# First attention: rest keys mixed by four 32-row, 64-column products per group, both pairs in one slot

## The chip, the cores and the metric

The kernel runs on one core of one Trainium2 chip. The metric is the device time of one execution in microseconds (us), the median of the runs shown.

## The reference

Four sequences of 512 tokens (width 128) go through four sub-layers, each added to the stream after a layer norm: a cross attention, a mixture of 16 experts and a shared one, a second cross attention, and a mixture of 8 experts. Only the first cross attention matters here. It has 16 heads of 64, and 154 context keys per sequence: 150 ordinary keys and 4 image keys with a softmax of their own.

```python
out = _attention(q_in, k_in, v_in)          # softmax over 150 keys
out_ipa = _attention(q_in, ipa_k, ipa_v)    # softmax over 4 keys
out = out + IPA_SCALE * out_ipa
return out @ Wo + bo + _lora(out, o_down, o_up, o_alpha)
```

## The kernel before, in words

The first attention passes over the four sequences b. Within a sequence the heads come in 4 groups g of 4 heads, and a group in 4 slots i. Scores of 128 queries by 150 keys go to PSUM banks 0 to 3 (`score`, L1078); VectorE takes the negated maxima (`scan`, L782), ScalarE the exponentials with their sums (L666), VectorE the reciprocals of a pair of heads (`recip`, L810), GpSimd normalises (L537, L539). Of the 150 keys the first 128 of each head stay in `probs`; the other 22 and the 4 image keys are kept in `rests`, 32 columns for each head, so that the four heads of a group fill 128 columns.

One group later TensorE turns the probabilities so that keys lie on the partitions (`turn_head`, L1104, through the two banks `turn`), and VectorE copies them out (`turn_out`, L812, copy at L816): `probs_t` for the 128 keys of each head, `probs_rt` for the rests, where head h of the group has partitions 32h to 32h+31. Then the values are mixed, two heads (a pair) in one PSUM bank, head 0 of the pair in partitions 0 to 63 and head 1 in 64 to 127. These are the events P. Event `Pg.p` stands in group g of the schedule and mixes pair p of the group two before (`(g + 2) % 4`), so P2 and P3 mix groups 0 and 1 of the same sequence, P0 and P1 groups 2 and 3 of the sequence before. Before the change a P issues two products of 128 rows by 64 columns (L1033) and one of 128 rows by 128 columns (L1035). `v_rem` holds, for each pair, the values of the rest keys of its two heads and zeros in the rows of the other pair, so that one full product over all of `probs_rt` gives both heads.

The other events of a slot are small pieces of work that share the same two PSUM banks, `work` (banks 6 and 7), taken in turn in the order in which the events are listed (`uses_of`, L112): K makes the keys of the next group (TensorE L1041, ScalarE L631, VectorE difference L738), IM the scores of the image keys (shift on VectorE L790), V0, V1 and VR the values (L1051, L1055), WO the output projection (L1062), XN and XT turned normalised tokens, GT and GTT the router's logits and their turn (L1072), CT the turned routing weights (difference on VectorE L748). TensorE waits for a bank's `work_free` before it writes it, and ScalarE and VectorE free it after reading. The mixed values leave by ScalarE (L628).

The order is written out by hand in `layer0_slots`: in a slot TensorE issues the scores of the next slot, then the slot's P events, then the turn of one head of the previous group (with the rests in the last slot), then the other events. ScalarE does the exponentials of the slot, then its share of the slot's events. VectorE, in a slot, does `scan`, in the third slot `recip` of pair 0 (in the first, that of pair 1 of the group before), then the copies of the turned probabilities and the events of the slot before; the routing (`routing`, L751, up to L774) is VectorE's share of GTT, and the layer norms of the tokens (L691 to L703) are put between. Each engine runs its list strictly in order. `post` is set for sequences 1 to 3 (they also finish the sequence before), `nxt` for 0 to 2. Behind the loop the last two groups are mixed by `LAYER0_END`.

Of the kernel before, what the change touches and what calls it, by code (L numbers as in the profile page):

```python
# [33 lines left out]
P = 128  # L34
D = 128
BATCH, SEQ = 4, 512
# [9 lines left out]
RPAD = 32  # L46
# [3 lines left out]
HEADS, DH = 16, 64  # L50
# [39 lines left out]
def layer0_slots(post, nxt):  # L90

    return {
        (0, 0): ["P0.0", "IM"] * post, (0, 1): ["P0.1"] * post + ["K1.0"], (0, 2): ["K1.1"], (0, 3): [],
        (1, 0): ["P1.0"] if post else ["IM"], (1, 1): ["P1.1"] * post + ["K2.0"], (1, 2): ["K2.1", "V0", "V1"],
        (1, 3): ["VR"] + ["WO"] * post,  # L100
        (2, 0): ["P2.0"], (2, 1): ["P2.1", "K3.0"], (2, 2): ["K3.1"] + ["XN"] * post, (2, 3): ["GT"] * post,
        (3, 0): ["P3.0"] + ["K4.0"] * nxt + ["GTT"] * post, (3, 1): ["P3.1"] + ["K4.1"] * nxt,
        (3, 2): ["XT"] * nxt, (3, 3): ["CT"] * post,
    }

# [6 lines left out]
def uses_of(events, alternate=99):  # L112

    at, counts, splits = {}, [0, 0], 0
    for n, event in enumerate(events):
        bank = n % 2 if n < alternate else 1
        counts[bank] += 1
        splits += event[0] in "KX" or event == "CT"  # L120
        at[event] = (bank, counts[bank], splits)
    return at, counts, splits
# [32 lines left out]
def program(nc, a, out):  # L155
    stack = ExitStack()

    def sem(name):
        return stack.enter_context(nc.semaphore(name))

    def sb(where, name, shape, dtype=F32):
        return where.enter_context(nc.sbuf_tensor(name, shape, dtype))

    with stack:
# [39 lines left out]
        with ExitStack() as l0:  # L204
# [6 lines left out]
            v_rem = sb(l0, "v_rem", [P, GROUPS, 2, 2, DH])  # L211
# [5 lines left out]
            probs_rt = sb(l0, "probs_rt", [P, SEQ])  # L217
# [92 lines left out]
        work = [psum[:, 6 + n, :] for n in range(2)]  # L310
# [45 lines left out]
        work_ready = [sem(f"work_ready{n}") for n in range(2)]  # L356
# [78 lines left out]
        FIRST_USES, END_USES = uses_of(LAYER0_FIRST), uses_of(LAYER0_END, LAYER0_END.index("WO") + 1)  # L435
# [27 lines left out]
        def place(event):  # L463

            return int(event[1]) % GROUPS, int(event[3])
# [454 lines left out]
        def attention0_tensor(pe):  # L920
# [9 lines left out]
            for n, (name, width) in enumerate((("q", D), ("k", CD))):  # L930
                for half in range(2):
                    for c in range(4):
                        rows = slice(P * (4 * half + c), P * (4 * half + c) + P)
                        last = nc.tensor.matmul(psum[:, 2 * n + half, width * c:width * c + width], up[name][:, rows], down[name][:],
                                                start=True, stop=True)
# [4 lines left out]
            for half in range(2):  # L940
                for i in range(GH):
                    for odd in range(2):
                        rows, p = slice(DH * odd, DH * odd + DH), GH * half + i
                        last = nc.tensor.matmul(psum[0:CD, 2 * half + odd, D * i:D * i + D], wk_t[rows, p, :], wq_t[rows, p, :],
                                                start=True, stop=True)
# [44 lines left out]
            def use(event, b, uses, before):  # L990

                at = uses[0]
                bank, n, _ = at[event]
                kind, dst = event[0], work[bank]


                needed = [0, 0]
                needed[bank] = n - 1

                def done(other):  # L1000
                    other_bank, m, _ = at[other]
                    needed[other_bank] = max(needed[other_bank], m)


                if kind == "P":
                    g, p = place(event)
                    pe.wait_ge(turned_out, 20 * b + (5 * int(event[1]) - 5))
                    if event == "P2.0":
                        for v in ("V0", "V1", "VR"):
                            done(v)  # L1010
                elif event == "V0":
                    pe.wait_ge(ctx_ready, b + 1)
                elif event == "WO":
                    done("P1.1")
                elif event == "XN":
                    pe.wait_ge(xn_out_ready, b)
                elif event == "XT":
                    pe.wait_ge(xn_in_ready, 1 if uses is FIRST_USES else b + 2)
                elif event == "GT":
                    done("XN")  # L1020
                elif event == "GTT":
                    done("GT")
                elif event == "CT":
                    pe.wait_ge(routed, b)
                for k, m in enumerate(needed):
                    if (m or k == bank) and not (isinstance(before[k], int) and before[k] + m == 0):
                        pe.wait_ge(work_free[k], before[k] + m)

                if kind == "P":
                    group = (g + 2) % 4  # L1030
                    for h in range(2):
                        head = GH * group + 2 * p + h
                        nc.tensor.matmul(dst[DH * h:DH * h + DH, :], v_main[:, DH * head:DH * head + DH], probs_t[:, 2 * p + h, :],  # L1033
                                         start=True, stop=False)
                    last = nc.tensor.matmul(dst, v_rem[:, group, p, :, :].rearrange("p h d -> p (h d)"), probs_rt[:],  # L1035
                                            start=False, stop=True)
                elif kind == "K":
                    g, p = place(event)
                    chunk = b + 1 if event[1] == "4" else b
                    for h in range(2):  # L1040
                        last = nc.tensor.matmul(  # L1041
                            dst[:, ORG * h:ORG * h + ORG], wqk[:, GH * g + 2 * p + h, :],
                            ctx_all[:, bass.ds(chunk, 1), C_KEY:C_KEY + ORG].rearrange("p a n -> p (a n)"), start=True, stop=True)
                elif event == "IM":
                    for t in range(NT):
                        last = split_product(dst[:, HEADS * IPA * t:HEADS * IPA * t + HEADS * IPA],
                                             [x[:, P * t:P * t + P] for x in xt_cur],
                                             [k[:, bass.ds(b, 1), :, :].rearrange("p a h j -> p (a h j)") for k in k_img])
                elif event in ("V0", "V1"):
                    half = int(event[1]) * 512  # L1050
                    last = nc.tensor.matmul(dst, ctx_cur[:, 0:MAIN], wv[:, half:half + 512], start=True, stop=True)  # L1051
                elif event == "VR":
                    for i in range(GH):
                        for n_w, (w, cols) in enumerate(((wv, C_REG), (wv_img, C_IPA))):
                            last = nc.tensor.matmul(  # L1055
                                dst[RPAD * i:RPAD * i + RPAD, 0:GROUPS * DH], ctx_cur[:, cols:cols + RPAD],
                                w[:].rearrange("p (g i d) -> p g i d", g=GROUPS, i=GH)[:, :, i, :],
                                start=n_w == 0, stop=n_w == 1)
                elif event == "WO":
                    for t in range(NT):  # L1060
                        for c in range(PAIRS):
                            last = nc.tensor.matmul(dst[:, D * t:D * t + D], mixed_t[:, c, P * t:P * t + P], wo[:, c, :],  # L1062
                                                    start=c == 0, stop=c == PAIRS - 1)
                elif event in ("XN", "XT"):
                    xn = xn_out if event == "XN" else xn_in
                    for t in range(NT):
                        last = nc.tensor.transpose(dst[:, P * t:P * t + P], xn[:, t, :], ident[:])
                elif event == "GT":
                    last = split_product(dst, [w[:] for w in gate_pad], [row(x, b - 1) for x in xt_b])
                elif event == "GTT":  # L1070
                    for t in range(NT):
                        last = nc.tensor.transpose(dst[:, P * t:P * t + P], gate_rows[:, P * t:P * t + P], ident[:])  # L1072
                elif event == "CT":
                    for t in range(NT):
                        last = nc.tensor.transpose(dst[0:E0, P * t:P * t + P], route[3][:, t, :], ident[:])
                last.then_inc(work_ready[bank], 1)
# [65 lines left out]
            chunks(pe, body)  # L1142
            before = uses_before(BATCH)
            for i in range(GH + 1):
                if i < 2:
                    use(f"P0.{i}", BATCH, END_USES, before)
                turn_head(BATCH - 1, GROUPS - 1, i)
            for event in LAYER0_END[2:5]:
                use(event, BATCH, END_USES, before)
# [1308 lines left out]
```

## Time and profile before

| | |
|---|---|
| median of 3 runs | 900.47 us (899.37 to 900.5) |
| profiled execution | 898.91 us, span 897.10 us |
| TensorE busy | 89% of the span |
| VectorE busy | 67% |
| ScalarE busy | 61% |
| GpSimd busy | 51% |

An instruction of the profile has a start and a duration in us, its engine (PE is TensorE, PEld its weight loads, DVE VectorE, ACT ScalarE, POOL GpSimd, SP the DMA queue's engine), its line in the kernel, and what it writes and reads. Where its engine sat idle before it, brackets say for how long and what ended the wait. Products overlap: a product's duration includes the way through the array after its last column has entered, so starts tell more than durations.

### The profile page before, as it was taken

The numbers are of one execution on the slowest core, as the hardware profiler recorded it, in microseconds if no ns is written. First come the engines' busy times: TensorE is split into PE (matmuls) and PEld (weight loads), VectorE is DVE, ScalarE is ACT, GpSimd is POOL, SyncE is SP. The second block draws the span as 40 slices with busy tenths as digits, with TensorE's granted clock in tenths as the row PEclk, the third lists the DMA queues.
The fourth block names the chain that finished last, engine by engine and source line by source line (L and its number), as shares of the span: only waits on it lengthen the run. The fifth ranks groups of instructions, "written<-read, shape, count | busy, mean of one in ns | idle before, by whom it ended". The sixth has DMA issues, their size and how long they took to land.

```text
span 897.1 us, 14792 instructions
## 1 busy us (share of the span) xinstructions
PE 799.4 (89%) x4205; PEld 599.0 (67%) x4205; DVE 602.5 (67%) x1459; ACT 547.0 (61%) x1669; POOL 455.2 (51%) x565
## 2 busy tenths in 40 slices
PE   8999899898989989999987887878877788999997
PEld 6876577676756667777766555555645556878785
DVE  2666657677473777676756777677747988656665
ACT  1376656656553664444458675857656667878785
POOL 1344343535344865565577674755544433545453
PEclk9789999999999999999995999999899999999999
DMA  9400000000000004000000000000000000000000
GB/s 221 163 1 1 1 1 0 0 0 1 1 1 26 12 1 188 1 0 0 0 0 1 1 2 0 0 0 1 1 1 1 0 1 0 1 12 0 12 1 23
DMA packets 9366, 15.29 MB, mean 17 GB/s; under 512 B 1536, under 2 KB 7936, under 8 KB 8928
## 3 DMA queue, kind: packets, MB, share of 16 engines
q1 hardware_dynamic: 7280, 11.44, 3.9%
q10 hardware_dynamic: 2032, 3.20, 1.5%
q8 instruction: 25, 0.41, 0.2%
q14 instruction: 29, 0.24, 0.1%
HBM read 13.59 MB, written 1.05 MB: 16 GB/s over the span
## 4 chain that ended last, share of the span: by engine, by line
PE 26%; DVE 9%; POOL 8%; issue 7%; ACT 4%; POOLq 0%; DVEq 0%; ACTq 0%
PE psum L486 3%; PE psum L487 3%; PE psum L488 3%; POOL probs L1500 3%; PE psum L1990 3%; PE psum L1991 3%; PE psum L1992 3%; POOL h_lo L1341 2%; ACT probs L1626 2%; DVE below L2234 1%; PE psum L1863 1%; DVE neg_max L1705 1%; PE psum L1873 1%; PE psum L1875 1%; DVE probs_t L1716 1%
## 5 line engine op out<-in xcount | busy, mean ns | idle before, releaser
L1626 ACT ACTIVATE probs<-psum,neg_max 128x154 f32<-128x154 f32 x256 | 97.0, 406 | 43.0 <-DVE neg_max L1705 42.9
L1341 POOL TENSOR_TENSOR h_lo<-h,h_hi 128x512 fp32r<-128x512 f32 x68 | 88.0, 1294 | 62.1 <-ACT h_hi L1290 61.7
L2095 ACT ACTIVATE act<-psum,b_cols 128x512 f32<-128x512 f32 x128 | 87.9, 687 | 35.0 <-PE psum L488 30.2
L666 ACT ACTIVATE probs<-psum,neg_max 128x150 f32<-128x150 f32 x256 | 95.1, 393 | 11.1 <-DVE neg_max L782 8.2
L2164 POOL TENSOR_TENSOR h_lo<-h,h_hi 128x512 fp32r<-128x512 f32 x48 | 62.6, 1304 | 75.8 <-ACT h_hi L2105 75.8
L2273 DVE TENSOR_TENSOR h<-act,psum 128x512 f32<-128x512 f32 x96 | 65.7, 685 | 39.6 <-PE psum L2012 32.2
L1310 ACT ACTIVATE silu<-psum 128x512 f32<-128x512 f32 x68 | 40.6, 597 | 72.9 <-PE psum L488 72.5
L1410 DVE TENSOR_TENSOR gated<-silu,psum 128x512 f32<-128x512 f32 x68 | 46.6, 685 | 39.9 <-PE psum L488 36.3
L537 POOL TENSOR_TENSOR rests<-probs,rden 128x88 f32<-128x88 f32 x64 | 21.5, 336 | 100.6 <-DVE rden L810 100.6
L2105 ACT ACTIVATE h_hi<-h 128x512 fp32r<-128x512 f32 x96 | 60.2, 628 | 15.4 <-DVE h L2273 15.3
L539 POOL TENSOR_TENSOR probs<-probs,rden 128x512 f32<-128x512 f32 x64 | 66.7, 1042 | 0.0
L1500 POOL TENSOR_TENSOR probs<-probs,rden 128x512 f32<-128x512 f32 x64 | 66.7, 1042 | 0.0
L816 DVE COPY probs_t<-psum 128x512 f32<-128x512 f32 x64 | 43.3, 679 | 34.7 <-PE psum L1115 34.3
L628 ACT ACTIVATE mixed_t<-psum 128x512 f32<-128x512 f32 x32 | 19.1, 597 | 72.6 <-PE psum L1035 72.5
L1705 DVE TENSOR_REDUCE neg_max<-psum 128x2 f32<-128x308 f32 x128 | 54.8, 474 | 6.9 <-PE psum L1850 6.6
L1850 PE MATMUL psum<-keys,q 128*128 128x154 f32 (+1 forms) x256 | 49.8, 315 | 9.2 <-ACT probs L1626 7.2
L1499 POOL TENSOR_TENSOR rests<-probs,rden 128x104 f32<-128x104 f32 x64 | 23.1, 361 | 68.0 <-DVE rden L1710 67.6
L782 DVE TENSOR_REDUCE neg_max<-psum 128x2 f32<-128x300 f32 x128 | 53.5, 460 | 5.8 <-PE psum L488 5.6
L1626 ACT ACTIVATION_READ_ACCUMULATOR probs<-psum,neg_max 128x1 f32 x256 | 56.9, 222 | 0.0
L1990 PE MATMUL psum<-h_hi,w2s_hi 128*128 128x512 f32 x128 | 52.4, 409 | 3.4 <-POOL h_lo L2164 3.4
L1716 DVE COPY probs_t<-psum 128x512 f32<-128x512 f32 x64 | 42.9, 675 | 18.0 <-PE psum L1863 17.8
L666 ACT ACTIVATION_READ_ACCUMULATOR probs<-psum,neg_max 128x1 f32 x256 | 54.7, 213 | 0.0
(280 smaller groups left out, 2370.3 us busy)
## 6 DMA issues: line engine op xcount, KB each, us to landing
raw<-in_w SPq DMA_DIRECT2D x2, 2048.0 KB, 9.7
raw<-in_w SPq DMA_DIRECT2D x1, 3264.0 KB, 12.9
x_tok<-in_x SPq DMA_DIRECT2D x4, 256.0 KB, 14.8
out<-x_tok SPq DMA_DIRECT2D x4, 256.0 KB, 2.3
wq_t<-in_wq_t ACTq DMA_DIRECT2D x1, 512.0 KB, 3.9
wo<-in_wo ACTq DMA_DIRECT2D x1, 512.0 KB, 13.9
ctx_all<-in_ctx ACTq DMA_DIRECT2D x1, 425.2 KB, 14.5
wk_t<-in_wk_t ACTq DMA_DIRECT2D x1, 384.0 KB, 7.4
```

What stands on the lines that cost most here:

```text
L539: nc.gpsimd.tensor_tensor(rows[:, :, 0:MAIN], rows[:, :, 0:MAIN], r.to_broadcast([P, NT, MAIN]), ALU.mult)\
L666: last = nc.scalar.activation(probs[g % 2][:, head, t, :], scores0[t][:, h, :], ACT.Exp, bias=neg_max[g % 2][:, head, t:t + 1], accum_out= ...
L782: nc.vector.tensor_reduce(neg_max[g % 2][:, pair, t], scores0[t], AX.X, ALU.max, negate=True)\
L1341: nc.gpsimd.tensor_tensor(h0_lo[e % 2][:], h0[e % 2][:], h0_hi[e % 2][:].bitcast(F32), ALU.subtract)\
L1500: nc.gpsimd.tensor_tensor(rows[:, :, 0:MAIN], rows[:, :, 0:MAIN], r.to_broadcast([P, NT, MAIN]), ALU.mult)\
L1626: last = nc.scalar.activation(probs1[g % 2][:, i, t, :], scores[i % 2][:, t, 0:CTX], ACT.Exp, bias=neg_max[g % 2][:, i, t:t + 1], accum_ou ...
L1705: nc.vector.tensor_reduce(neg_max[g % 2][:, i, t], scores[i % 2][:, t, 0:CTX], AX.X, ALU.max, negate=True)\
L1990: nc.tensor.matmul(dst, w[0], h, start=start, stop=False)
L2095: nc.scalar.activation(act1[u % 4][:], up1[u % 4], ACT.Gelu_apprx_tanh, bias=b1_cols[:, u:u + 1]).then_inc(gelu_done, 1)
L2105: nc.scalar.activation(h1_hi[u % 4][:], src[:], ACT.Copy).then_inc(h1_hi_done, 1)
L2164: engine.tensor_tensor(h1_lo[u % 4][:], src[u % 4][:], h1_hi[u % 4][:].bitcast(F32), ALU.subtract)\
L2273: nc.vector.tensor_tensor(h1[u % 4][:], act1[u % 4][:], spread[e % 2], ALU.mult).then_inc(h1_done, 1)
```

## The change

Both P events of a group stand in its first slot. Each issues its two products of 128 rows by 64 columns as before, into its own bank; the rest keys of all four heads then follow in a row, one product of 32 rows by 64 columns for each head, pair 0 into its bank and pair 1 into the other. Each bank is announced after its second small product. At the end of the first attention P0.0 and P0.1 likewise come before the first turn. Which of the two banks an event gets follows from the order, so it changes for some events.

```diff
-        (0, 0): ["P0.0", "IM"] * post, (0, 1): ["P0.1"] * post + ["K1.0"], (0, 2): ["K1.1"], (0, 3): [],
-        (1, 0): ["P1.0"] if post else ["IM"], (1, 1): ["P1.1"] * post + ["K2.0"], (1, 2): ["K2.1", "V0", "V1"],
+        (0, 0): ["P0.0", "P0.1", "IM"] * post, (0, 1): ["K1.0"], (0, 2): ["K1.1"], (0, 3): [],
+        (1, 0): ["P1.0", "P1.1"] if post else ["IM"], (1, 1): ["K2.0"], (1, 2): ["K2.1", "V0", "V1"],
         (1, 3): ["VR"] + ["WO"] * post,
-        (2, 0): ["P2.0"], (2, 1): ["P2.1", "K3.0"], (2, 2): ["K3.1"] + ["XN"] * post, (2, 3): ["GT"] * post,
-        (3, 0): ["P3.0"] + ["K4.0"] * nxt + ["GTT"] * post, (3, 1): ["P3.1"] + ["K4.1"] * nxt,
+        (2, 0): ["P2.0", "P2.1"], (2, 1): ["K3.0"], (2, 2): ["K3.1"] + ["XN"] * post, (2, 3): ["GT"] * post,
+        (3, 0): ["P3.0", "P3.1"] + ["K4.0"] * nxt + ["GTT"] * post, (3, 1): ["K4.1"] * nxt,
...
-                    last = nc.tensor.matmul(dst, v_rem[:, group, p, :, :].rearrange("p h d -> p (h d)"), probs_rt[:],
-                                            start=False, stop=True)
+                    if p == 1:
+
+                        for pair in range(2):
+                            held = at[f"P{g}.{pair}"][0]
+                            for h in range(2):
+                                rows = slice(RPAD * (2 * pair + h), RPAD * (2 * pair + h) + RPAD)
+                                last = nc.tensor.matmul(work[held][DH * h:DH * h + DH, :], v_rem[rows, group, pair, h, :],
+                                                        probs_rt[rows, :], start=False, stop=True)
+                            last.then_inc(work_ready[held], 1)
+                    return
...
-                if i < 2:
-                    use(f"P0.{i}", BATCH, END_USES, before)
+                if i == 0:
+                    for p in range(2):
+                        use(f"P0.{p}", BATCH, END_USES, before)
```

## Rows read from the trace of the kernel before

**Rows 1.** The page, part 1: busy time, share of the span, instructions.

```profile
PE 799.4 (89%) x4205; PEld 599.0 (67%) x4205; DVE 602.5 (67%) x1459; ACT 547.0 (61%) x1669; POOL 455.2 (51%) x565
```

**Rows 2.** Busy time by stretch, one pass: engines, granted clock, DMA share, GB/s.

```profile
182.20:242.80 60.60, 57.91 (x373) 42.48 (x372) 39.99 (x115) 36.66 (x155) 25.16 (x50) 1.00 0.00 1
```

**Rows 3.** Line L1033: idle time of its engine before it, us, times, by releaser.

```profile
  DVE probs_rt L816: 15.8, 15
```

**Rows 4.** Timeline of TensorE, 102.4 to 104.6, one mixing step, in short stretches.

```profile
102.52 0.65 PE L1033 MATMUL psum<-probs_t,v_main 128*64 128x512 f32 x2
...
103.00 0.60 PE L1033 MATMUL psum<-probs_t,v_main 128*64 128x512 f32 x2
...
103.53 1.12 PE L1035 MATMUL psum<-probs_rt,v_rem 128*128 128x512 f32 x2
...
104.49 0.60 PE L1115 MATMUL psum<-ident,probs 128*128 128x128 f32 x4
```

**Rows 5.** Lines L934 and L944 of the preparation: products in one row strip, in two.

```profile
L934 PE MATMUL psum<-q_down_t,q_up x16: 270/270/372, 10.3 to 12.1; 32*128 32x128 f32 x16
...
L944 PE MATMUL psum<-wq_t,wk_t x32: 269/269/347, 16.8 to 18.5; 64*96 64x128 f32 x32
```

**Rows 6.** Timelines of PE, ACT and DVE, 161 to 171, the interval with P1.

```profile
161.08 1.08 PE L1033 MATMUL psum<-probs_t,v_main 128*64 128x512 f32 x4 [1.69 <-DVE probs_rt L816]
...
163.25 0.60 ACT L628 ACTIVATE mixed_t<-psum 128x512 f32<-128x512 f32 x1 [2.24 <-PE psum L1035]
...
165.35 0.20 DVE L810 RECIPROCAL rden<-den 128x8 f32<-128x8 f32 x1 [0.22 <-ACT probs L666]
167.01 0.69 DVE L816 COPY probs_t<-psum 128x512 f32<-128x512 f32 x1 [1.46 <-PE psum L1115]
...
169.76 0.47 DVE L738 TENSOR_TENSOR k_st<-psum,k_st 128x300 fp32r<-128x300 f32 x1
...
170.28 1.12 PE L1051 MATMUL psum<-wv,ctx_cur 96*128 96x512 f32 x2 [0.15 <-DVE k_st L738]
```

**Rows 7.** Timeline of DVE, 185 to 187, the interval with P2.

```profile
185.46 1.11 DVE L703 TENSOR_SCALAR xn_out<-x_tok,moments,rstd_out 128x128 f32 x4
```

**Rows 8.** Timeline, 194.4 to 208.6, the interval with P3 up to the next P0.

```profile
194.54 1.08 PE L1033 MATMUL psum<-probs_t,v_main 128*64 128x512 f32 x4
...
197.46 0.62 PE L1072 MATMUL psum<-ident,gate_rows 128*128 128x128 f32 x4
...
198.12 0.23 ACT L642 ACTIVATE route<-psum 128x64 f32<-128x64 f32 x1
...
198.50 0.19 DVE L754 TENSOR_SCALAR route<-route 128x64 f32<-128x64 f32 x1
...
201.85 0.84 DVE L782 TENSOR_REDUCE neg_max<-psum 128x2 f32<-128x300 f32 x2
...
205.00 0.68 DVE L741 TENSOR_TENSOR xt_cur<-psum,xt_cur 128x512 fp32r<-128x512 f32 x1
...
207.90 1.08 PE L1033 MATMUL psum<-probs_t,v_main 128*64 128x512 f32 x4
```

**Rows 9.** Timelines of PE and DVE, 146 to 155, the interval with P0.

```profile
146.28 1.08 PE L1033 MATMUL psum<-probs_t,v_main 128*64 128x512 f32 x4
...
148.61 0.28 PE L486 MATMUL psum<-k_img,xt_cur 128*128 x1
...
154.53 0.47 DVE L738 TENSOR_TENSOR k_st<-psum,k_st 128x300 fp32r<-128x300 f32 x1 [0.28 <-ACT k_st L631]
```

**Rows 10.** Timelines of PE and ACT, 267 to 281, the end of the first attention.

```profile
271.62 1.04 PE L1115 MATMUL psum<-ident,probs 128*128 128x128 f32 x8
...
275.04 1.08 PE L1033 MATMUL psum<-probs_t,v_main 128*64 128x512 f32 x4 [0.78 <-DVE probs_rt L816]
...
279.27 0.60 ACT L628 ACTIVATE mixed_t<-psum 128x512 f32<-128x512 f32 x1 [1.47 <-PE psum L1035]
...
280.02 7.38 PE L1062 MATMUL psum<-wo,mixed_t 128*128 128x128 f32 x64 [0.78 <-ACT mixed_t L628]
```

## The prediction

> **What bounds the kernel now.** I read the engine totals first, then the stage of the change, then one mixing step instruction by instruction, then the chains from one mixing step to the next. TensorE is busy for most of the span [rows 1]; in the first attention, one pass over a sequence takes 60.6 us with TensorE busy for 57.9 of them, at the full granted clock [rows 2]. That looks like a TensorE bound, but a busy mark covers the modelled tail of each product. The mixing lines say more [rows 3]: before 15 mixing steps, 15.8 us in all, TensorE sat idle until VectorE had copied the last turned probabilities (probs_rt) out of PSUM. So at nearly every group border about 1 us is lost to the chain ScalarE exponentials, VectorE reciprocal, VectorE copies. TensorE is nearly full, and yet the end of each group is released by other engines. What TensorE saves only counts where it shortens that chain too.
>
> **One mixing step.** Fp32 products come as two passes of 512 columns. The two heads of a pair lie in different column halves: both first passes start together at 102.52, both second ones at 103.00; the rest product follows at 103.53 and the next work at 104.49 [rows 4]. From this I take: loading 64 columns of weights 0.05, a pass 0.43, two passes 0.85, changing to the next array shape 0.10 (103.00 + 0.43 = 103.43 against 103.53), loading 128 columns 0.11 (0.96 − 0.85). A pair is 0.05 + 0.85 + 0.10 + 0.96, about 1.97 us; a group has two.
>
> **The change, part by part.** (1) Two full rest products per group go, 2 × 0.96. (2) Four products of 32 rows × 64 columns come, in different row strips, writing two banks. No row has this shape. Nearest for row strips: the preparation's 64-row products at L944 alternate between two row halves and two banks, 32 instructions from 16.8 to 18.5, 0.055 each, where L934, all in one row strip, needs 10.3 to 12.1 for 16, 0.115 each [rows 5]. So row strips ran side by side there, and column halves do so in rows 4. Bounds: all four at once 0.85, all one after another 4 × 0.85 = 3.4. I take all at once, by rows 4 and 5, with some 0.02 of staggered starts. (3) Both pairs move into the group's first slot. The block is then 0.05 + 0.85 + 0.85 + 0.10 + 0.05 + 0.85 + 0.02 = 2.8 us, plus 0.2 for changing back to full weights, 3.0 against 3.9: about 1.0 per group, 16 groups, 16 us of TensorE time. No DMA moves and VectorE and GpSimd get no new instruction. The weight loads of the second pair lie under the first pair's passes.
>
> **What the move costs.** The bank of pair 0 is now announced only when the whole block is done, so its ScalarE copy starts later; behind that copy, in order, stand the second copy, the next exponentials and the keys' copy. TensorE's turn of head 0 stands behind 2.8 instead of 1.97, and VectorE waits for it with all that is queued behind. And with both pairs side by side the two PSUM banks swap for what follows in the slot: the next events now need the banks of this very block. I work out four typical intervals from the start s of a mixing step; all 16 are one of them or the end.
>
> *Interval with P1* [rows 6]. Now: copy at s + 2.17 (so 0.20 behind the products), reciprocal, when the exponentials are done, s + 4.27, VectorE's copy of turned head 1 at s + 5.93 (late, for TensorE has the second pair in front), last key difference 169.76 to 170.23, and that releases the second value product at 170.28. Then: block ends s + 2.8, copies at s + 3.0 and s + 3.6; copy to reciprocal is 2.10 now and 2.70 with a second copy, so reciprocal s + 5.7, turned head 1 at s + 5.8. The wait for TensorE is gone, the wait for the reciprocal has taken its place. Of the 0.83 saved per pair little is left: 0.1 at that copy, up to 0.5 at the key difference right behind it. I take 0.4, with 0 to 0.9 as bounds (0.9 is the whole TensorE saving).
>
> *Interval with P2* [rows 7]. The 1.1 us of output normalisation on VectorE stands behind the copy of turned head 0, so it starts 1.0 later, and VectorE then runs without a gap up to the next P. I take 0.2 gained; −0.3 to 0.9.
>
> *Interval with P3* [rows 8]. Here the routing of the tokens hangs on GTT: turn, ScalarE exponential, then 3.4 us of VectorE work (198.50 to 201.85), and behind it VectorE runs on without a gap until the difference of the next xt_cur at 205.00, which releases the next pass's scores. Now GTT starts at s + 2.92. Then: copy of pair 0 ends s + 3.6, K4.0 gets its bank 0.15 later (s + 3.75; at the end WO follows its last copy by as much, 279.27 + 0.60 to 280.02 [rows 10]); copy of pair 1 ends s + 4.2, GTT gets that bank at s + 4.35. So GTT and the routing start 1.4 later, and nothing in between absorbs it: VectorE is the chain. **Loss 1.4**, 0.5 to 1.7 as bounds. In the three passes where post is set; sequence 0 has no routing and I give its interval with P3 a gain.
>
> *Interval with P0* [rows 9]. IM follows 2.33 behind s now; then it needs pair 0's bank, s + 3.75. VectorE's image shift is 1.4 later, but the second pair no longer stands ahead of K1.0, so the key difference of 154.53 moves to about 154.0: 0.5 gained, 0 to 0.9.
>
> *The end* [rows 10]. The turns that begin at 271.62 begin 1.1 earlier, of which VectorE's five copies leave 0.8; from P1 to WO it is 4.98 now (275.04 to 280.02) and 2.8 + 0.2 + 1.2 + 0.15 = 4.35 then, 0.6. Together 1.4.
>
> **Sum.** Sequence 0 has two intervals (P2, P3) at 0.5: 1.0. P0 3 × 0.5 = 1.5, P1 3 × 0.4 = 1.2, P2 3 × 0.2 = 0.6, P3 3 × −1.4 = −4.2, end 1.4. Total 1.5 us gained out of 16 us that TensorE saves. The profiled execution took 898.91 (span 897.10), so 897.4; the median of the runs is 900.47, 1.56 above it, so **899.0**.
>
> **Rivals.** *A, the TensorE saving arrives.* If TensorE is the bound after all, 16 × 1.0 comes off: 884.5, half of it 892. For it: 57.9 of 60.6 busy. Against: 15 idle waits for probs_rt, and the P3 loss, which TensorE's speed does not touch. 0.20 for 884 to 893.
>
> *B, slower: the four products run two at a time.* Heads 0 and 1 come from different row strips and write the same bank; in rows 5 the row halves wrote different banks, so no row shows this. If such a pair has to take turns, each block is two rounds, 0.85 longer; the block is on the chain of every interval above, 16 × 0.85 = 13.6, so 912.6; it decides as soon as the block measures 3.6 or more. One after another it would be 16 × 2.56 = 41, so 940. Against: two column halves share a bank in rows 4 without taking turns. 0.13. The Trainium skill, TensorEngine Tiling (Array Packing), section Gotcha 1: PSUM Pressure, states "Different row tiles cannot access same PSUM bank simultaneously"; by that rule this rival would be the outcome, by the rows alone the forecast.
>
> *C, slower with the products all at once.* ScalarE's second copy and the later reciprocal push every interval by 0.3 instead of pulling it: 16 × 0.3 on top of the P3 losses, about 904. 0.14.
>
> **How the numbers follow.** Forecast 0.53, A 0.20, B 0.13, C 0.14. A measurement of this kernel can tell about 0.2% from no change, 1.8 us: 898.7 to 902.3. The forecast lies at that edge; with its bounds it runs from 896 to 902, so I split it 0.20 faster, 0.29 same, 0.04 slower. Faster 0.20 + 0.20 = 0.40, same 0.29, slower 0.04 + 0.13 + 0.14 = 0.31. The range 890 to 907 holds the forecast, C and the near part of A; it leaves out B and the rest of A.
>
> **What the changed profile would show.** Right: in the new line's group the eight passes of one block start in two bunches of four, 0.43 apart; a block ends 2.8 after its start; GTT starts about 4.3 behind P3, the routing 1.4 later than now; ScalarE's wait for mixing products is longer at the first copy and gone at the second; TensorE's busy time in a pass falls by about 4 us with the pass's length nearly unchanged, and idle time before mixing steps grows. Wrong: a block of 3.6 or more (B); a pass shorter by over 2 us, with no idle growth before the mixing steps (A); P3 intervals not longer than 13.4 us (the routing's delay is absorbed).

## The result, and the profile after

The changed kernel takes 905.32 us (median of 7 runs, 903.24 to 908.91) against 900.47: a ratio of 1.006, with a 95% interval of 1.0035 to 1.0084. It is slower by 0.6%, where 899.0 had been forecast; the time lies inside the range, but on the other side of the kernel before. The profiled execution is a long one (908.91, span 907.1), so lengths inside the first attention are compared here, not whole spans.

The block does what was forecast. One block of the changed kernel on TensorE's timeline:

```profile
60.90 1.94 PE L1033 MATMUL psum<-probs_t,v_main 128*64 128x512 f32 x8 [0.75 <-ACT v_rem L650]
62.77 1.09 PE L1041 MATMUL psum<-probs_rt,v_rem 32*64 32x512 f32 x8
63.79 0.44 PE L1123 MATMUL psum<-ident,probs 128*128 128x128 f32 x2
```

and the same line in a stretch cut at 62.9, which shows how many of its passes have begun by then:

```profile
62.77 0.66 PE L1041 MATMUL psum<-probs_rt,v_rem 32*64 32x512 f32 x4
```

From 60.90 to 63.79 it is 2.89 us with the change back to full weights, where two pairs took 2 × 1.97 [rows 4]. The first passes of all four heads start within 0.13 us: four row strips run together, two of them into each bank.

Where the time went is seen by cutting the first attention at the first product of each group's mixing (from the starts of line L1033; "end" is from END's P0 to the first product of the mixture). All in us, sequences in order; the columns e1 to e4 are the experiments below, each from its own profile:

| interval from | before | changed | e1 | e2 | e3 | e4 |
|---|---|---|---|---|---|---|
| P2 + P3, sequence 0 | 23.7 | 22.1 | 22.1 | 22.0 | 23.7 | 23.9 |
| P0 | 14.8, 14.8, 13.7 | 14.3, 14.3, 13.1 | 14.3, 14.3, 13.0 | 14.3, 14.3, 13.0 | 14.8, 14.8, 13.7 | 14.9, 14.9, 13.9 |
| P1 | 22.8, 21.2, 21.2 | 21.9, 21.9, 20.5 | 20.5, 23.1, 20.4 | 22.1, 20.5, 20.5 | 22.8, 21.2, 21.2 | 21.2, 21.2, 21.2 |
| P2 | 12.3, 12.3, 12.2 | 11.5, 11.5, 11.5 | 11.5, 11.5, 11.5 | 12.7, 12.7, 12.7 | 13.5, 13.5, 13.4 | 12.6, 12.6, 12.6 |
| P3 | 13.6, 13.4, 12.2 | **17.2, 17.0, 14.4** | 15.0, 14.8, 14.4 | 11.8, 11.8, 10.3 | 12.1, 12.0, 10.6 | 15.6, 17.6, 15.1 |
| end | 20.0 | 21.3 | 20.1 | 18.6 | 20.0 | 23.2 |

Ten of the fifteen stretches between two mixing steps, the two of sequence 0 among them, got shorter, by 0.5 to 1.0; the three with P3 got 9.4 us longer together, the end 1.3, and the second P1 0.7. (A P1 interval of 21.8 or more begins with a stretch at half clock; all kernels but e4 show one or two, the kernel before in its first P1: see the last section.)

The second P3 interval, 195.67 to 212.66, answers to [rows 8]. TensorE's timeline, changed kernel:

```profile
195.67 1.94 PE L1033 MATMUL psum<-probs_t,v_main 128*64 128x512 f32 x8
...
199.41 0.77 PE L1049 MATMUL psum<-ctx_all,wqk 96*128 x4 [0.20 <-ACT mixed_t L628]
200.02 0.60 PE L1080 MATMUL psum<-ident,gate_rows 128*128 128x128 f32 x4
...
200.60 0.30 PE L487 MATMUL psum<-k_st,xt_cur 128*128 128x300 f32 x1
200.74 0.30 PE L488 MATMUL psum<-k_st,xt_cur 128*128 128x300 f32 x1
...
203.51 0.60 PE L1075 MATMUL psum<-ident,xn_in 128*128 128x128 f32 x4
206.04 1.09 PE L1123 MATMUL psum<-ident,probs 128*128 128x128 f32 x4 [1.93 <-DVE probs_t L816]
207.77 1.11 PE L1123 MATMUL psum<-ident,rests 128*128 128x128 f32 x4 [0.63 <-DVE probs_t L816]
...
209.78 0.45 PE L487 MATMUL psum<-k_st,xt_cur 128*128 128x300 f32 x1
210.03 0.45 PE L488 MATMUL psum<-k_st,xt_cur 128*128 128x300 f32 x1
...
212.66 1.19 PE L1033 MATMUL psum<-probs_t,v_main 128*64 128x512 f32 x4
```

VectorE's timeline, same stretch:

```profile
201.06 0.18 DVE L754 TENSOR_SCALAR route<-route 128x64 f32<-128x64 f32 x1
...
204.41 0.84 DVE L782 TENSOR_REDUCE neg_max<-psum 128x2 f32<-128x300 f32 x2
...
207.56 0.68 DVE L741 TENSOR_TENSOR xt_cur<-psum,xt_cur 128x512 fp32r<-128x512 f32 x1
```

Busy time by stretch, columns as in [rows 2] (the granted clock is the third from the end):

```profile
195.67:203.95 8.28, 8.08 (x56) 5.57 (x56) 5.01 (x25) 3.62 (x13) 2.17 (x7) 1.00 0.00 0
203.95:206.04 2.09, 0.16 (x3) 0.01 (x1) 2.02 (x8) 1.14 (x7) 0.61 (x2) 1.00 0.00 0
206.40:212.60 6.20, 5.57 (x24) 4.62 (x22) 5.10 (x11) 3.43 (x16) 1.93 (x4) 0.50 0.00 0
```

Three steps make up the 3.6 us. The routing starts 5.39 behind P3 (201.06 − 195.67) instead of 3.96 [rows 8]: 1.43 late. VectorE's run from there to the difference of xt_cur is 6.50 long in both kernels, so the delay passes on whole. But from that difference to the next P0 it is 5.10 instead of 2.90 (205.00 to 207.90 [rows 8]): 2.20 more, and no instruction has been added there. TensorE had issued all it could by 203.95 and then did next to nothing for 2.1 us; from 206.4 to 212.6 its clock stands at 0.50, the 1.2 GHz level. Score products that start 0.14 apart at full clock (200.60, 200.74) start 0.25 apart there (209.78, 210.03). 1.43 + 2.20 = 3.63, the measured 16.99 − 13.36.

### The profile page after: what moved, and what is told of

Its sections match the earlier page's. It is cut to its first block, busy times and chain, and to the rows that moved or that the text cites. A ratio compares the mean times of both kernels' runs of the same rounds, so it can differ in the third digit from the quotient of the medians.

```text
span 907.1 us, 14919 instructions
## 1 busy us (share of the span) xinstructions
PE 801.1 (88%) x4269; PEld 601.3 (66%) x4269; DVE 599.3 (66%) x1459; ACT 544.9 (60%) x1669; POOL 455.2 (50%) x565
## 4 chain that ended last, share of the span: by engine, by line
PE 26%; DVE 9%; POOL 8%; issue 8%; ACT 4%; POOLq 0%; DVEq 0%; ACTq 0%
PE psum L486 3%; PE psum L488 3%; PE psum L487 3%; POOL probs L1509 3%; PE psum L1999 3%; PE psum L2001 3%; PE psum L2000 3%; POOL h_lo L1350 2%; ACT probs L1635 2%; DVE below L2243 1%; PE psum L1872 1%; DVE neg_max L1714 1%; PE psum L1882 1%; PE psum L1884 1%; DVE found L2256 1%
## 5 line engine op out<-in xcount | busy, mean ns | idle before, releaser
L666 ACT ACTIVATE probs<-psum,neg_max 128x150 f32<-128x150 f32 x256 | 95.5, 399 | 17.3 <-DVE neg_max L782 14.4
L1508 POOL TENSOR_TENSOR rests<-probs,rden 128x104 f32<-128x104 f32 x64 | 23.2, 362 | 70.9 <-DVE rden L1719 70.5
## 6 DMA issues: line engine op xcount, KB each, us to landing
raw<-in_w SPq DMA_DIRECT2D x2, 2048.0 KB, 10.3
raw<-in_w SPq DMA_DIRECT2D x1, 3264.0 KB, 13.9
x_tok<-in_x SPq DMA_DIRECT2D x4, 256.0 KB, 14.9
ctx_all<-in_ctx ACTq DMA_DIRECT2D x1, 425.2 KB, 15.6
```

Of the source, the lines that this page charges most:

```text
L666: last = nc.scalar.activation(probs[g % 2][:, head, t, :], scores0[t][:, h, :], ACT.Exp, bias=neg_max[g % 2][:, head, t:t + 1], accum_out= ...
```

## The experiments

The ratios are to runs of the kernel before taken together with the experiment (median 900.96 us for e1 to e4, 901.28 for e5 and e6). The changed kernel's 905.32 was taken apart from them, beside 900.47.

**e1: fill the idle stretch, touch nothing else.** Is the low clock a cause, or only a mark of waiting? In the two P3 intervals that have an XT, products that nobody reads go into the bank of XT, ahead of it:

```diff
                     xn = xn_out if event == "XN" else xn_in
+                    if event == "XT" and uses is USES[1, 1]:
+                        for n in (512, 512, 256):
+                            nc.tensor.matmul(dst[:, 0:n], v_main[:, 0:P], v_main[:, 0:n], start=True, stop=True)
```

> The changed kernel with 2.1 us of products that nobody reads put ahead of the turn of the next tokens (XT), into the bank that XT then overwrites, in the two intervals with P3 that have an XT and a routing. VectorE's chain is not touched. Theory (the routing comes 1.4 us later, TensorE sits idle for 2.1 us, its clock falls to 0.5 and the twelve score products before the next P0 take twice their time): the granted clock of the two intervals stays at 1.0 and each falls from 17.0 to 17.2 us to about 14.8, the median by 4 to 5 us to about 901. Rival (the later routing alone costs the 3.6 us, the clock is a by-product that costs nothing): both intervals stay at 17, the median at 905.

Measured: 898.46 us (12 runs), ratio to the kernel before 0.9976 (0.9956 to 0.9996). The stretches of e1, the two P3 intervals:

```profile
128.16:143.16 15.00, 13.72 (x87) 9.50 (x87) 11.16 (x40) 7.74 (x31) 4.79 (x11) 1.00 0.01 2
192.07:206.86 14.79, 13.51 (x87) 9.52 (x87) 11.14 (x40) 7.73 (x31) 4.79 (x11) 1.00 0.00 0
```

TensorE and VectorE on e1's timeline, second interval:

```profile
199.91 2.31 PE L1076 MATMUL psum<-v_main 128*128 128x512 f32 x6
202.06 0.60 PE L1078 MATMUL psum<-ident,xn_in 128*128 128x128 f32 x4
...
206.86 0.65 PE L1033 MATMUL psum<-probs_t,v_main 128*64 128x512 f32 x2
```

```profile
197.46 0.19 DVE L754 TENSOR_SCALAR route<-route 128x64 f32<-128x64 f32 x1
...
203.96 0.68 DVE L741 TENSOR_TENSOR xt_cur<-psum,xt_cur 128x512 fp32r<-128x512 f32 x1
```

The routing still starts 5.39 behind P3 (197.46 − 192.07): the delay is untouched. From 203.96 to the next P0 it is 2.90 again, as before the change, the clock is 1.00, and each interval is back by 2.2. What stays, 15.0 and 14.8 against 13.6 and 13.4, is 1.4, the routing's delay. The rival falls: the clock costs time by itself. The single runs agree: their mean granted clock was 0.943 to 0.952 in the changed kernel and 0.950 to 0.959 in e1. The median fell by nearly 7 us from the changed kernel's, more than the 4.4 of the two intervals. In the profile the end was 1.2 shorter too, and so were the stretches ahead of the first mixing step (1.1) and behind the first attention (1.2), where the code is the same; so the two intervals, and not the median, measure the fill.

**e2: take the delay away.** GTT goes ahead of the P3 pair on TensorE and ScalarE, and its routing ahead of the copies of the turned probabilities on VectorE:

```diff
-        (3, 0): ["P3.0", "P3.1"] + ["K4.0"] * nxt + ["GTT"] * post, (3, 1): ["K4.1"] * nxt,
+        (3, 0): ["GTT"] * post + ["P3.0", "P3.1"] + ["K4.0"] * nxt, (3, 1): ["K4.1"] * nxt,
...
+                        if "GTT" in waiting:
+                            use("GTT", b, uses, before)
                         for args in turns:
                             turn_out(*args)
                         for event in waiting:
-                            use(event, b, uses, before)
+                            if event != "GTT":
+                                use(event, b, uses, before)
...
-                        mine = [e for e in slots[g, i] if e[0] == "P"]
+                        mine = [e for e in slots[g, i] if e[0] == "P" or e == "GTT"]
```

> The changed kernel with the turn of the router's logits (GTT) ahead of the P3 pair on TensorE and ScalarE, and the routing ahead of the turned probabilities on VectorE. Theory: the routing starts about 1.3 us behind P3's slot instead of 5.4, TensorE has no long idle stretch, the clock of the P3 intervals stays near 1.0, they shrink from 17.0 to about 12 us, and with the third of them and the end the median falls by about 15 us to about 890, below both kernels. Rival (the block of eight small passes, or the bank swap, slows the intervals by itself): P3 intervals of 15 us or more, median not below 900.

Measured: 892.84 us, ratio to the kernel before 0.9911 (0.9888 to 0.9933): it beats both kernels. A P3 interval of e2, and where its routing starts on VectorE:

```profile
191.97:203.77 11.80, 10.97 (x78) 8.02 (x77) 10.06 (x38) 7.53 (x31) 3.61 (x9) 1.00 0.00 0
```

```profile
192.33 0.20 DVE L754 TENSOR_SCALAR route<-route 128x64 f32<-128x64 f32 x1 [0.25 <-ACT route L642]
...
200.88 0.68 DVE L741 TENSOR_TENSOR xt_cur<-psum,xt_cur 128x512 fp32r<-128x512 f32 x1
```

The routing starts 0.4 behind P3 instead of 5.4, the clock holds, and the interval is 5.2 shorter than in the changed kernel. The P2 intervals grew by 1.2 each, 3.6 in all, more than the 2.8 by which the median misses the 890 that were expected: GTT waits for VectorE's copy of GT, and P3 stands behind it. The end, where the clock now holds too, is 18.6 against 20.0 before: the 1.4 that the prediction gave it.

**e3: the same reordering on the kernel before.** The same edit, with P3.1 left in its slot.

> The kernel before with the same reordering of GTT and routing. Theory: its P3 intervals fall from 13.4 to about 12 us and the median by about 4.5 us to 896; the change is then worth the difference between this and the changed kernel with the same reordering, some 6 us. Rival (the change gains nothing anywhere): the two reordered kernels stand within 2 us of one another.

Measured: 900.18 us (12 runs), ratio 0.9993 (0.9972 to 1.0013): no change, where 896 was expected. The P3 intervals did fall, by 1.3 to 1.5, but the P2 intervals rose by nearly as much, 1.2 each, for the reason just named. VectorE's timeline of e3, ahead of the P3 that starts at 197.92:

```profile
195.99 0.68 DVE L816 COPY probs_rt<-psum 128x512 f32<-128x512 f32 x1
196.59 0.68 DVE L728 COPY gate_rows<-psum 128x512 f32<-128x512 f32 x1
```

P3 could have followed the copy that ends at 196.67; GTT makes it wait for the one that ends at 197.27, and takes its own time besides. So the reordering alone is worth nothing that the medians show; with the change it is worth over 12 us (905.32 − 892.84), and the change on top of the reordering is worth 900.18 − 892.84 = 7.3 us.

**e4: the move without the small products.** Both pairs in the first slot, but each with its full rest product:

```diff
-                    if p == 1:
...
-                    return
+                    last = nc.tensor.matmul(dst, v_rem[:, group, p, :, :].rearrange("p h d -> p (h d)"), probs_rt[:],
+                                            start=False, stop=True)
```

> Both pairs in the first slot as in the changed kernel, but with the full 128 x 128 rest product for each pair as before: the move alone. Theory: a block takes 3.9 us instead of 2.8, each of the 16 intervals is about 1 us longer than in the changed kernel, the routing starts about 1 us later still: median about 920. Rival (the small products gain nothing, or the move costs nothing): 905, or 900.

Measured: 917.17 us, ratio 1.0181 (1.0156 to 1.0206). The move alone costs 16 us against the kernel before, and by the medians the small products give back 12 of them; by the profiles, 8 in the first attention. Its two P3 intervals with an XT are a trial of the clock that nobody arranged:

```profile
133.57:149.20 15.63, 12.43 (x77) 8.77 (x77) 11.15 (x40) 7.84 (x31) 4.79 (x11) 1.00 0.00 1
197.97:215.60 17.63, 14.94 (x76) 10.80 (x76) 12.49 (x43) 8.70 (x36) 5.12 (x13) 0.82 0.00 1
```

The same code, once with the clock at 1.00 and once at 0.82 on average: 2.0 us apart. In both, the routing starts 6.0 behind P3 (139.59 − 133.57, 204.00 − 197.97), 2.1 later than before the change. Where the clock held, the interval is 2.0 longer than before, the delay and no more.

**e5: GT copied by ScalarE, on top of e2.** To take the wait out of the P2 intervals:

```diff
+                elif event == "GT":
+                    nc.scalar.activation(gate_rows[:], held, ACT.Copy).then_inc(work_free[bank], 1)
...
-                    nc.vector.tensor_copy(gate_rows[:], held).then_inc(done, 1)
+                    if uses is END_USES:
+                        dve.wait_ge(work_ready[bank], before[bank] + n)
+                        nc.vector.tensor_copy(gate_rows[:], held).then_inc(done, 1)
```

> The changed kernel with GTT and the routing ahead of the P3 pair, as in the earlier run of that name, and besides with the router's logits (GT) copied out of PSUM by ScalarE instead of VectorE. There the interval with P2 had grown from 11.5 to 12.7 us, since GTT and with it P3 had to wait for VectorE's copy, which stands behind the copies of the turned probabilities. Theory (that wait is all of it): the P2 intervals fall back by 0.6 to 1.0 us, the median by 2 to 3 us to about 890. Rival (ScalarE has no room there, and its exponentials are pushed back): P2 intervals stay at 12.7 or the next interval grows by as much, median 893.

Measured: 892.04 us, ratio 0.9889 (0.9872 to 0.9907). P2 fell from 12.7 to 11.9 as expected, P3 rose from 11.8 to 12.0; the medians of e5 and e2 cannot be told apart, for their 95% intervals overlap. In the profiles P2 and P3 together give back 1.8, but e5's P1 intervals (23.1, 21.8, 20.5) are 2.4 longer than e2's and its end (20.2) is 1.6 longer, and these begin with stretches near half clock that are shorter in e2 (first P1) or not there (second P1 and end; in e5 0.59 from 157.38 to 160.80 and 0.53 from 258.93 to 262.30). Whether that is what held back the 2 to 3 us in the other runs too is not shown.

**e6: the small products without the move.** Each pair in its old slot, with two products of 32 rows by 64 columns for its own heads:

```diff
-                    last = nc.tensor.matmul(dst, v_rem[:, group, p, :, :].rearrange("p h d -> p (h d)"), probs_rt[:],
-                                            start=False, stop=True)
+                    for h in range(2):
+                        rows = slice(RPAD * (2 * p + h), RPAD * (2 * p + h) + RPAD)
+                        last = nc.tensor.matmul(dst[DH * h:DH * h + DH, :], v_rem[rows, group, p, h, :], probs_rt[rows, :],
+                                                start=False, stop=True)
```

> The kernel before, each pair in its old slot, with two products of 32 rows by 64 columns for the pair's own two heads in place of the full rest product: the small products alone, without the move. Theory (row strips run together even into one bank, so two heads take one round, as long as the full product): a pair takes 1.9 to 2.1 us against 1.97, all intervals stay within 0.3 us, the median within 3 us of the kernel before. Rival (two row strips that write one bank take turns): a pair takes 2.8 us, and the median rises by 15 us or more.

Measured: 904.43 us, ratio 1.0048 (1.0026 to 1.0071). One pair of e6 on TensorE's timeline:

```profile
105.51 1.08 PE L1033 MATMUL psum<-probs_t,v_main 128*64 128x512 f32 x4
106.52 1.07 PE L1037 MATMUL psum<-probs_rt,v_rem 32*64 32x512 f32 x4
107.52 0.55 PE L1117 MATMUL psum<-ident,probs 128*128 128x128 f32 x3
```

A pair takes 2.01 us against 1.97, and the first weight load of the work behind it starts only with that work (both at 107.52); before the change it came 0.42 ahead (104.07, the work at 104.49). The median is 3.2 above the kernel before, at the edge of the 3 that were allowed; the first P1 interval holds a longer stretch at half clock than the kernel before (24.2 against 22.8). The other intervals grew by 0.1 to 0.3. Two heads in one round are no faster than one full product: the gain needs all four in one round, and that needs the move.

## Why the prediction was wrong

**Right: the block.** 2.8 us was worked out, and 2.89 with the change back to full weights measured. Rival B, two strips that take turns in one bank, did not occur; the Trainium skill's sentence on row tiles and PSUM banks (TensorEngine Tiling (Array Packing), section Gotcha 1: PSUM Pressure), read as taking turns, would have made the block 3.6; the measurement differs from it and decides: two strips that write one bank, in different partitions, start together.

**Right: the delay of the routing.** 1.4 was worked out from the two bank waits and the longer block; 1.43 is measured, and e1 leaves 1.4 in the interval when the clock is taken out. The path is right but for one of the waits: K4.0 does wait for pair 0's bank (0.20, to 199.41), but the second copy is done before K4.0 is, so GTT follows at once (200.02) and pair 1's bank adds nothing.

**Wrong: the P3 term, "Loss 1.4", as a whole.** It lost 3.6, 3.6 and 2.2 (14.37 − 12.15 in the last sequence). The step that failed is that TensorE's own work behind the delay was carried over at its old durations. I had read the granted clock once, as 1.00 over a whole pass [rows 2], though an earlier pass in the same trace held a stretch at half clock (last section), and had even written that idle time would grow, without asking what the engine does after an idle stretch. The price of it: 2.2 in each of the first two P3 intervals, shown by e1. The last P3 and the end hold a stretch at 0.50 too, from 267.5 to 277.8:

```profile
272.08 3.68 PE L1033 MATMUL psum<-probs_t,v_main 128*64 128x512 f32 x8 [1.48 <-DVE weight_t L748]
...
277.60 1.15 PE L1123 MATMUL psum<-ident,probs 128*128 128x128 f32 x8
```

The block that opens the end takes 5.52 us there (272.08 to 277.60) instead of 2.89, and this is the term "end 1.4" gone wrong by the same step: the end gained 1.4 in e2, where the clock holds, and lost 1.3 here. No run fills the idle time in that place alone.

**Too small: the gains.** P0 gained the 0.5 that was forecast. P1 gained 0.7 where no half-clock stretch stands in it (20.45 against 21.16), not 0.4: the copy of turned head 1 came 0.24 earlier behind the mixing step, not 0.1, and the key difference behind it 0.66, as VectorE's wait of 0.27 for the keys' copy closed. P2 gained 0.8, not 0.2: behind the normalisation VectorE waited three times, 1.39 us in all, where I had it run without a gap, and these waits are gone. Together the gains are 2.0 us above the forecast, and but for them the time would lie further off. Rival A is thereby answered: of the 1.0 us that TensorE saves per group 0.5 to 1.0 arrives where the clock is the same in both kernels, most often 0.5 to 0.8, and behind a late routing nothing.

**Rival C gave about the measured time for another reason.** It had ScalarE's second copy push every interval by 0.3; the intervals without routing became shorter, not longer. That 904 was on its list is no merit of its mechanism. Its sum was wrong too: 904 is the forecast plus 16 × 0.3, with the gains left in, though C has every interval pushed "instead of" pulled; without the gains, 900.5 + 4.2 + 4.8 is about 909.

All intervals together are 228.1 us before and 232.4 after, 4.4 us more: 9.4 more in the three with P3, 1.3 more at the end, 6.3 less in the others. The medians differ by 4.85, but that the two agree is partly chance: the spans of the two profiles differ by 10.0, of which 1.8 lie ahead of the first mixing step and 3.8 behind the first attention, where the code is the same. The five profiles with both pairs in one slot spend 611.9 to 613.8 us behind the first attention, the three without 608.6 to 611.2; why is not shown.

## What to carry to other kernels

When work is put together into one block on the engine that looks full, ask what stood between the parts: here a small transpose that starts a long chain on another engine. Start such a chain first and part of the saving arrives (7.3 us of the 16, e2 against e3). And price a delay on TensorE's side twice, once for the waiting and once for the work behind it at the lower clock: here the waiting cost 1.4 us in each of two intervals and the clock behind it 2.2.

## What the hardware showed that was not expected

- 2.1 us with next to no TensorE work (0.16 us busy) were followed by about 6 us at 0.50, during which TensorE was 90% busy (5.57 of 6.20). Before the change TensorE's longest wait in this interval was 1.08 us, and the clock stayed at 1.00:

```profile
205.22 0.65 PE L1115 MATMUL psum<-ident,rests 128*128 128x128 f32 x4 [1.08 <-DVE probs_t L816]
```

- The kernel before has such a stretch too, at the start of its first P1 interval, which is 22.8 long where the other two are 21.2 (busy time by stretch, ahead of the first and the second P1 and at their start). TensorE had been busy as little ahead of the one as ahead of the other, 1.5 of 3.6 us:

```profile
94.00:97.60 3.60, 1.48 (x11) 1.25 (x12) 3.56 (x10) 2.51 (x14) 2.46 (x5) 0.99 0.01 2
97.60:101.00 3.40, 3.40 (x6) 1.02 (x7) 2.58 (x6) 0.00 (x0) 2.25 (x7) 0.51 0.00 0
157.50:161.10 3.60, 1.50 (x12) 1.27 (x12) 3.56 (x10) 2.49 (x14) 2.44 (x4) 1.00 0.00 0
161.10:164.50 3.40, 3.40 (x18) 1.89 (x20) 3.38 (x8) 1.25 (x6) 2.23 (x7) 1.00 0.00 0
```

- So the fall is not certain. In e4, too, one of two equal intervals had it and the other did not, with 2.0 us between them, though TensorE waited in both for the same copy. The clock held behind the wait of 2.12 us and fell behind that of 1.93; what decides it is not shown.

```profile
144.76 0.65 PE L1115 MATMUL psum<-ident,probs 128*128 128x128 f32 x4 [2.12 <-DVE probs_t L816]
...
208.98 0.97 PE L1115 MATMUL psum<-ident,probs 128*128 128x128 f32 x4 [1.93 <-DVE probs_t L816]
```

- Products whose results are overwritten unread were enough to hold the clock in both intervals that got them (e1): 2.1 us of them saved 2.2 us each time.
